# Routing in 30 dependent steps in place of 41, with the first weight split and the last projection moved

## The chip, the cores and the metric

The kernel runs on one core of a Trainium2 chip. A core has five engines that run side by side, each with its own instruction stream: TensorE (PE in the profile, its weight loads PEld) multiplies matrices into PSUM banks, VectorE (DVE) and ScalarE (ACT) do element work, GpSimd (POOL) does element work and issues gathers and scatters, SyncE (SP) issues the other transfers. They wait for each other through semaphores. The metric is the device time in microseconds (us) of one execution.

## The reference

1024 tokens (16 batches of 64) of width 512 pass through three layers, each behind a layer norm and added to the residual: a cross attention over 512 keys, a recurrent layer with cumulative sums along each batch's 64 tokens, and a mixture of 8 experts. The last one is what the change is about:

```
router_logits = x @ kernel_router            # 1024 x 8
probs   = softmax(router_logits)             # over the 8 experts
weights, indices = top_k(probs, 2)
shares  = softmax(weights)                   # over the two chosen
expert e: down_e( silu(x @ gate_e) * (x @ up_e) )
out     = sum over the two chosen experts of share * expert output
```

## The kernel before

**Precision.** Each fp32 operand of a large product is split into a rounded high part (ScalarE, `..._hi`) and a remainder (VectorE or GpSimd, `..._lo`), and a product is three matmuls: hi·hi, hi·lo, lo·hi (`split_matmul`, L1290 to L1292). A weight piece is split in halves of 128 x 2048; `piece_high` (ScalarE, L745) and `piece_rest` (VectorE, through the helper at L811) do it, and `piece_lo[n]` counts the halves that are ready.

**Stages.** Attention ends at about 620 us. The recurrent layer works in 4 steps of 256 tokens (`STEPS`); each step has two units u = 0, 1 of 256 channels. A unit ends with its mixed output, whose high part ScalarE writes (`mixed_high`, L707) and whose remainder VectorE writes (`mixed_rest`, L1049) into `o_hi` and `o_lo`; unit u owns chunks 2u and 2u+1 of the four. `second_output` multiplies the four chunks by the projection weight into the PSUM banks `swap[0]` and `swap[1]`, one for each 128 tokens (24 matmuls), VectorE adds the residual (L1058), takes the norm's statistics, GpSimd makes the reciprocal root (L470, L472), VectorE normalizes (L1074), TensorE transposes (L1453), ScalarE copies, TensorE multiplies by the router (L1460), ScalarE copies the 8 logits per token (L718, semaphore `lg_out`). The banks `swap` serve the projection, the transposes and the logits in turn. For the last step all this comes after the loop, with nothing else left to do in the layer.

**Routing.** VectorE then runs a chain of small steps on tiles of 128 x 64 (128 tokens of each of 8 token tiles, 8 experts): each goes through `link`, which raises `routing` and waits for it, so that a step starts when the one before has finished. Steps 1 and 2 are the maximum and the subtraction, ScalarE takes the exponential (`prob`), and VectorE divides by the sum, picks the first and second expert (lowest index first where equal, by `backwards` = 8 minus the index), and adds both choices into `picked`. TensorE counts: `before` (a strictly triangular matrix) times `picked` gives each token's place among the tokens of its tile, `ones` times `picked` gives the count of each tile and expert. VectorE turns the counts into places: a scan over the tiles, the number of 128-row slots that each expert needs, their running sum, each pair's slot, the slot tile it lies in (`starts_behind`, compared with 25 tile starts), its place in the tile. `at_place` and `rows_in` are one-hot and value matrices; 16 matmuls (L1497) turn them into the lists `token_of` and `result_of`, whose cast raises `routed`.

**Experts.** Behind `routed`, GpSimd gathers the rows of tile 0 (L520), TensorE transposes them, ScalarE and VectorE split them (`xgT_hi`, `xgT_lo`), and the tile loop begins: gate and up products of the first half (piece 0), of the second half (piece 1), silu on VectorE, transposes, down products (pieces 2 and 3). SyncE loads a piece of the next expert when `piece_lo` says that the one before has been split. GpSimd splits piece 0 of expert 0 itself, between the copies of the normed tokens and the first gather (L512 to L515); VectorE splits pieces 1, 2 and 3 behind the routing chain (L1267 to L1271).

**Order.** All orders are written out by hand, each engine's instructions run in the order written.

Of the kernel before, what the change touches and what calls it, by code (L numbers as in the profile page):

```python
# [5 lines left out]
P = 128  # L6
TOK, D, B, SEQ, KEYS = 1024, 512, 16, 64, 512
HEADS, DK = 16, 32
C = D // P
NT = TOK // P  # L10
# [16 lines left out]
SHARE_STEP = 18  # L27
SLOTS_STEP = 41
# [18 lines left out]
def program(nc, x, ctxT, mask, wq, bq, wk, wv, bv, wf, bf, wq1, bq1, wk1, bk1, wk2, bk2, wproj, bproj, router,  # L47
# [5 lines left out]
    with ExitStack() as stack:  # L53
# [71 lines left out]
        with ExitStack() as b_scope:  # L125
# [25 lines left out]
            prob, chosen1, chosen2, work, picked, inside, ahead, count_in = (  # L151
                state[:, size * n:size * n + size].rearrange("p (a b) -> p a b", a=8) for n in range(8))
            starts_behind = key_inv[:, 0:TOP * NT * (SLOT_TILES + 2)].rearrange("p (a t) -> p a t", t=SLOT_TILES + 2)
# [8 lines left out]
            tiles_of, tiles_to, tiles_from = (sbb(n, [P, EXPERTS], F32) for n in ("tiles_of", "tiles_to", "tiles_from"))  # L162
            slot, slot_tile, place = (sbb(n, [P, TOP, NT], F32) for n in ("slot", "slot_tile", "place"))
# [64 lines left out]
        rstd_step, rstd_done, xn_done, bf_added = sem("rstd_step"), sem("rstd_done"), sem("xn_done"), sem("bf_added")  # L228
        w_hi, w_lo, wq_split = sem("w_hi"), sem("w_lo"), sem("wq_split")
# [154 lines left out]
        def _(pool):  # L384
# [75 lines left out]
            for table, pattern in ((tile_start, [[P, SLOT_TILES + 2]]), (place_no, [[1, P]])):  # L460
# [347 lines left out]
        def _(dve):  # L808
# [275 lines left out]
            dve.wait_ge(tables_made, 12)  # L1084
# [65 lines left out]
            link(nc.vector.tensor_tensor(prob[:, :, :], prob[:, :, :], spread(col[:, :]), ALU.mult))  # L1150

            link(nc.vector.tensor_reduce(top1[:, :], prob[:, :, :], AX, ALU.max))
            link(nc.vector.tensor_tensor(work[:, :, :], prob[:, :, :], spread(top1[:, :]), ALU.is_equal))
            link(nc.vector.tensor_tensor(work[:, :, :], work[:, :, :], backwards[:, :, :], ALU.mult))
            link(nc.vector.tensor_reduce(col[:, :], work[:, :, :], AX, ALU.max))
            link(nc.vector.tensor_tensor(chosen1[:, :, :], backwards[:, :, :], spread(col[:, :]), ALU.is_equal))
            link(nc.vector.scalar_tensor_tensor(work[:, :, :], chosen1[:, :, :], -4.0, prob[:, :, :], ALU.mult, ALU.add))
            link(nc.vector.tensor_reduce(top2[:, :], work[:, :, :], AX, ALU.max))
            link(nc.vector.tensor_tensor(picked[:, :, :], work[:, :, :], spread(top2[:, :]), ALU.is_equal))
            link(nc.vector.tensor_tensor(picked[:, :, :], picked[:, :, :], backwards[:, :, :], ALU.mult))  # L1160
            link(nc.vector.tensor_reduce(col[:, :], picked[:, :, :], AX, ALU.max))
            link(nc.vector.tensor_tensor(chosen2[:, :, :], backwards[:, :, :], spread(col[:, :]), ALU.is_equal))
            link(nc.vector.tensor_tensor(picked[:, :, :], chosen1[:, :, :], chosen2[:, :, :], ALU.add))
            link(nc.vector.tensor_tensor(col[:, :], top2[:, :], top1[:, :], ALU.subtract))
            assert done[0] == SHARE_STEP
            link(nc.vector.tensor_scalar(over[:, :, :], limits[:, :, :], 0.0, None, ALU.is_gt))

            dve.wait_ge(count_mm, 1)
            link(nc.vector.tensor_copy(count_in[:, :, :], swap[1][:, 0:NT * EXPERTS].rearrange("p (i e) -> p e i", e=EXPERTS)))
            link(nc.vector.tensor_tensor_scan(ahead[:, :, :].rearrange("p e i -> p (e i)"), over[:, :, :].rearrange("p e i -> p (e i)"),  # L1170
                                              count_in[:, :, :].rearrange("p e i -> p (e i)"), 0.0, ALU.mult, ALU.add))
            link(nc.vector.tensor_tensor(over[:, :, :], limits[:, :, :], ahead[:, :, NT - 1:NT].to_broadcast([P, EXPERTS, NT]), ALU.is_lt))
            link(nc.vector.tensor_reduce(tiles_of[:, :], over[:, :, :], AX, ALU.add))

            link(nc.vector.tensor_scalar(tiles_of[:, :], tiles_of[:, :], 1.0, None, ALU.max))
# [433 lines left out]
```

## Time and profile before

| | us |
|---|---|
| median of 3 runs | 1184.95 (1182.6 to 1185.72) |
| the profiled execution | 1184.86 |
| its span, first to last instruction | 1183.1 |
| busy in the span: TensorE, VectorE, ScalarE, GpSimd | 1067.8, 905.9, 590.6, 181.3 |

A span's busy share is an average over stages with different limits: TensorE is busy 90% of the span, but the stage of this change is one in which the engines take turns. It is read from the chain of waits (what released each step that ended last) and from the timelines of the engines there. Times in a row count from the span's start. The granted clock is TensorE's: 1.00 is 2.4 GHz, 0.50 is 1.2 GHz.

### The profile page before, as it was taken

Reading aid. Unit: us, or ns where it says so; the run is one execution under the profiler, and the core shown is the slowest. Engines: PE = TensorE matmul, PEld = TensorE weight load, DVE = VectorE, ACT = ScalarE, POOL = GpSimd, SP = SyncE. Lnnn points to the kernel's source line nnn. Section 1 sums busy time; section 2 is a strip of 40 time slices with the busy share of each in tenths; the row PEclk is TensorE's granted clock in tenths of the full one; section 3 lists DMA queues with packets and bytes.
Section 4 is the critical chain, followed back from the end, with each engine's and each line's share of the span. In section 5 each row is a group of like instructions: output and inputs, shape, how many; then the busy total and the mean of one; then the engine's idle time right before and its main releaser. Section 6 shows DMA issues by size and latency. Waiting matters only on the chain.

```text
span 1183.1 us, 18095 instructions
## 1 busy us (share of the span) xinstructions
PE 1067.8 (90%) x5460; PEld 905.8 (77%) x5461; DVE 905.9 (77%) x1722; ACT 590.6 (50%) x1092; POOL 181.3 (15%) x181
## 2 busy tenths in 40 slices
PE   4999999999999999999976888745999999999991
PEld 3788888888888888888766788634788888888881
DVE  5589899998989999898978998856367765665644
ACT  3577677667767666776544223221154452452420
POOL 4511100111100111110003332231011101101100
PEclk9999999999999999999979878766999999999996
DMA  5210011110011111001012200334055555355106
GB/s 222 89 45 13 35 44 44 44 44 35 9 44 44 44 44 44 23 22 44 1 72 80 72 0 1 129 155 169 19 196 213 186 207 192 113 211 191 36 18 231
DMA packets 19443, 101.39 MB, mean 86 GB/s; under 512 B 3344, under 2 KB 3344, under 8 KB 12240
## 3 DMA queue, kind: packets, MB, share of 16 engines
q1 hardware_dynamic: 16288, 90.74, 21.3%
q0 software_dynamic: 3120, 10.23, 2.6%
q8 instruction: 17, 0.28, 0.1%
q14 instruction: 18, 0.15, 0.0%
HBM read 91.78 MB, written 9.18 MB: 85 GB/s over the span
## 4 chain that ended last, share of the span: by engine, by line
PE 73%; DVE 16%; issue 4%; ACT 4%; DMA 2%; POOL 0%; DVEq 0%; ACTq 0%; SPq 0%; POOLq 0%
PE proj L1290 10%; PE proj L1292 10%; PE proj L1291 10%; PE turn L1402 3%; PE gate L1290 3%; PE gate L1291 3%; PE gate L1292 3%; PE up L1292 3%; PE up L1291 3%; PE up L1290 3%; PE y_ps L1290 3%; PE y_ps L1292 3%; PE y_ps L1291 3%; PE mix L1346 3%; PE score L1392 2%
## 5 line engine op out<-in xcount | busy, mean ns | idle before, releaser
L811 DVE TENSOR_TENSOR w_lo<-w_raw,w_hi 128x2048 fp32r<-128x2048 f32 x46 | 104.0, 2290 | 43.2 <-ACT w_hi L745 37.9
L652 ACT ACTIVATE keys<-proj 64x512 fp32r<-64x512 f32 x128 | 75.8, 592 | 103.5 <-PE proj L1292 101.8
L417 POOL TENSOR_TENSOR qbd_lo<-qT,qbd_hi 32x256 fp32r<-32x256 f32 x64 | 48.7, 761 | 479.1 <-PE score L1393 458.6
L745 ACT ACTIVATE w_hi<-w_raw 128x2048 fp32r<-128x2048 f32 x48 | 90.0, 1910 | 51.2 <-PE y_ps L1292 29.3
L780 ACT ACTIVATE gate_tanh<-gate 128x512 f32<-128x512 f32 x38 | 22.7, 599 | 167.2 <-PE up L1292 167.2
L1290 PE MATMUL proj<-ctx_hi,wk_hi 128*128 128x512 f32 x256 | 101.7, 397 | 1.9 <-issue 0.8
L1290 PE MATMUL proj<-wv_hi,ctx_hi 128*128 128x512 f32 x256 | 102.8, 402 | 0.0
L1291 PE MATMUL proj<-wv_lo,ctx_hi 128*128 128x512 f32 x256 | 100.1, 391 | 0.0
L1291 PE MATMUL proj<-ctx_lo,wk_hi 128*128 128x512 f32 x256 | 100.1, 391 | 0.0
L1292 PE MATMUL proj<-wv_hi,ctx_lo 128*128 128x512 f32 x256 | 100.1, 391 | 0.0
L1292 PE MATMUL proj<-ctx_hi,wk_lo 128*128 128x512 f32 x256 | 100.0, 391 | 0.0
L911 DVE CUSTOM_DVE_ANT_0 soft<-score,mask_add 128x512 f32<-128x512 f32 x128 | 86.0, 688 | 18.1 <-issue 13.7
L657 ACT ACTIVATE soft<-soft,neg_max 128x512 f32<-128x512 f32 x128 | 92.2, 724 | 13.2 <-DVE neg_max L911 12.1
L811 DVE TENSOR_TENSOR keys<-proj,keys 64x512 fp32r<-64x512 f32 x128 | 88.1, 688 | 8.0 <-ACT keys L652 5.1
L661 ACT ACTIVATE pt_both<-turn 128x512 fp32r<-128x512 f32 x128 | 72.8, 596 | 37.2 <-PE turn L1402 36.8
L1224 DVE SCALAR_TENSOR_TENSOR silu<-gate_tanh,gate 128x512 f32<-128x512 f32 x38 | 26.1, 688 | 83.7 <-ACT gate_tanh L780 82.9
L811 DVE TENSOR_TENSOR pt_both<-turn,pt_both 128x512 fp32r<-128x512 f32 x128 | 86.3, 684 | 3.0 <-ACT pt_both L661 2.0
L1346 PE MATMUL mix<-pt_both,v_both 128*128 128x256 f32 x512 | 73.6, 291 | 2.2 <-DVE aT L946 2.2
L923 DVE TENSOR_SCALAR soft<-soft,row_inv 128x512 f32<-128x512 f32 x128 | 69.6, 544 | 4.5
L1346 PEld LDWEIGHTS mix<-pt_both,v_both 128*128 128x128 f32 x512 | 67.1, 191 | 7.5 <-DVE aT L946 2.4
L1402 PE MATMUL turn<-ident,soft 128*128 128x128 f32 x512 | 69.7, 275 | 0.0
L1402 PEld LDWEIGHTS turn<-ident,soft 128*128 128x128 f32 x512 | 60.8, 141 | 8.5 <-issue 0.2
(256 smaller groups left out, 2766.0 us busy)
## 6 DMA issues: line engine op xcount, KB each, us to landing
w_raw<-in_gate_up SPq DMA_DIRECT2D x16, 2048.0 KB, 7.7
ctx_raw<-in_ctxT SPq DMA_DIRECT2D x16, 1024.0 KB, 4.8
w_raw<-in_down SPq DMA_DIRECT2D x16, 1024.0 KB, 4.8
mask_raw<-in_mask SPq DMA_DIRECT2D x32, 128.0 KB, 2.5
w_raw<-results SPq DMA_DIRECT2D x8, 512.0 KB, 7.8
resid<-in_x SPq DMA_DIRECT2D x2, 1024.0 KB, 7.8
l_raw<-in_wk SPq DMA_DIRECT2D x2, 1024.0 KB, 5.8
normed_rows<-xn SPq DMA_DIRECT2D x8, 256.0 KB, 6.6
```

The lines of the kernel that those rows point to most:

```text
L652: nc.scalar.activation(keys[own, j, half, :], proj[u % 2][own, :], ACT.Copy).then_inc(kv_hi, 1)
L657: nc.scalar.activation(probs[:, j % 4, :], scores[:, j % 2, :], ACT.Exp, bias=neg_max[:, j:j + 1], scale=-1.0, accum_out=row_sum[:, j:j + ...
L661: nc.scalar.activation(pt_both[:, 0, j, :, :], turn[j % 2][:, :].rearrange("p (c n) -> p c n", c=C), ACT.Copy).then_inc(pt_hi_done, 1)
L745: nc.scalar.activation(hi, raw, ACT.Copy).then_inc(piece_hi[n], 1)
L811: return nc.vector.tensor_tensor(out_lo, whole, hi.bitcast(F32), ALU.subtract)
L911: nc.vector.tensor_tensor_reduce(out=scores[:, j % 2, :], in0=score[j % 2][:, :], in1=mask_add[:, :], scale=-SCALE, scalar=3e38, op0=ALU.a ...
L923: nc.vector.tensor_scalar(probs[:, j % 4, :], probs[:, j % 4, :], row_inv[:, j:j + 1], None, ALU.mult).then_inc(p_done, 1)
L1290: pe.matmul(out_, l_hi, r_hi, start=first, stop=False)
L1291: pe.matmul(out_, l_hi, r_lo, start=False, stop=False)
L1292: return pe.matmul(out_, l_lo, r_hi, start=False, stop=last)
L1346: last = pe.matmul(mix[k % 2][:, 256 * n:256 * n + 256], v_both[:, kt, m, :, :].rearrange("p l n -> p (l n)"), pt_both[:, :, m, kt, :], st ...
L1402: last = pe.transpose(turn[j % 2][:, P * kt:P * kt + P], probs[:, j % 4, P * kt:P * kt + P], ident[:, :])
```

## The change

Four things change. (1) Choices: the first expert comes from the logits (where the subtraction gave 0), not from the divided probabilities; the second from the undivided exponentials, where the first has exactly 1; sum and reciprocal follow behind the choices and enter only the share. (2) Counts: `picked` is kept expert by expert, a scan over the tiles (`picked_to`, cleared at each expert by `reset`) runs ahead of the counts, and three matmuls give each pair's place among all tokens and each expert's total. (3) Places: with `limits` -1 in its first column no expert has zero tiles, `tile_edge` has a 0 ahead of the running sums, both choices are multiplied and summed in one step each, and the slot's tile comes from rounding (adding and subtracting 1.5 x 2^23 x 128) in place of comparing with every start. `place_no` and `place` are both negative. (4) Moves: VectorE splits piece 0 of expert 0, ahead of the gathered tile, and piece 1 behind it; the last projection runs its first two chunks as soon as those of unit 0 and the banks are there. In the diff, removed routing lines are those printed above.

```diff
-SHARE_STEP = 18
-SLOTS_STEP = 41
+PICKED_STEP = 13
+SHARE_STEP = 16
+SLOTS_STEP = 30
+ROUNDS_TO_TILES = 1.5 * 2 ** 23 * P
...
+            pool.wait_ge(tables_made, 12)
+            nc.gpsimd.memset(limits[:, :, 0:1], -1.0).then_inc(tables_made, 1)
+            nc.gpsimd.memset(tile_edge[:, 0:1], 0.0).then_inc(tables_made, 1)
             second_norm(1, slice(NT - 1, NT))
...
             keep_normed(STEPS - 1)
-
-            for k in range(PIECE_PARTS[0]):
-                pool.wait_ge(piece_hi[0], k + 1)
-                hi, lo, raw = (piece_parts(0, part)[k] for part in (w_part_hi, w_part_lo, w_raw))
-                nc.gpsimd.tensor_tensor(lo, raw, hi.bitcast(F32), ALU.subtract).then_inc(piece_lo[0], 1)
...
-            dve.wait_ge(tables_made, 12)
+            dve.wait_ge(tables_made, 14)
...
+            nc.vector.tensor_scalar(reset[:, :, :], limits[:, :, :], 0.0, None, ALU.is_gt).then_inc(reset_made, 1)
+            dve.wait_ge(reset_made, 1)
             dve.wait_ge(lg_out, NT)
             link(nc.vector.tensor_reduce(top1[:, :], logits[:, :, :], AX, ALU.max))
             link(nc.vector.tensor_tensor(work[:, :, :], logits[:, :, :], spread(top1[:, :]), ALU.subtract))
+            link(nc.vector.scalar_tensor_tensor(tied[:, :, :], work[:, :, :], 0.0, backwards[:, :, :], ALU.is_equal, ALU.mult))
+            link(nc.vector.tensor_reduce(col[:, :], tied[:, :, :], AX, ALU.max))
+            link(nc.vector.tensor_tensor(chosen1[:, :, :], backwards[:, :, :], spread(col[:, :]), ALU.is_equal))
             dve.wait_ge(prob_exp, 1)
+            link(nc.vector.scalar_tensor_tensor(work[:, :, :], chosen1[:, :, :], -4.0, prob[:, :, :], ALU.mult, ALU.add))
+            link(nc.vector.tensor_reduce(top2[:, :], work[:, :, :], AX, ALU.max))
+            link(nc.vector.tensor_tensor(tied[:, :, :], work[:, :, :], spread(top2[:, :]), ALU.is_equal))
+            link(nc.vector.tensor_tensor(tied[:, :, :], tied[:, :, :], backwards[:, :, :], ALU.mult))
+            link(nc.vector.tensor_reduce(col[:, :], tied[:, :, :], AX, ALU.max))
+            link(nc.vector.tensor_tensor(chosen2[:, :, :], backwards[:, :, :], spread(col[:, :]), ALU.is_equal))
+            link(nc.vector.tensor_tensor(picked[:, :, :].rearrange("p e i -> p i e"), chosen1[:, :, :], chosen2[:, :, :], ALU.add))
+
+            link(nc.vector.tensor_tensor_scan(raw_flat(picked_to[:, :, :]), raw_flat(reset[:, :, :]), raw_flat(picked[:, :, :]),
+                                              0.0, ALU.mult, ALU.add))
+            assert done[0] == PICKED_STEP
             link(nc.vector.tensor_reduce(col[:, :], prob[:, :, :], AX, ALU.add))
             link(nc.vector.reciprocal(col[:, :], col[:, :]))
...
+            link(nc.vector.scalar_tensor_tensor(col[:, :], top2[:, :], -1.0, col[:, :], ALU.add, ALU.mult))
             assert done[0] == SHARE_STEP
...
             dve.wait_ge(count_mm, 1)
...
+            link(nc.vector.tensor_tensor(over[:, :, :], limits[:, :, :],
+                                         swap[1][:, 0:EXPERTS].unsqueeze(2).to_broadcast([P, EXPERTS, NT]), ALU.is_lt))
             link(nc.vector.tensor_reduce(tiles_of[:, :], over[:, :, :], AX, ALU.add))
...
+            link(nc.vector.tensor_tensor_scan(tiles_to, ones[:, 0:EXPERTS], tiles_of[:, :], 0.0, ALU.mult, ALU.add))
+
+            link(nc.vector.scalar_tensor_tensor(inside[:, :, :], tile_edge[:, 0:EXPERTS].unsqueeze(1).to_broadcast([P, NT, EXPERTS]),
+                                                float(P), swap[0][:, 0:NT * EXPERTS].rearrange("p (e i) -> p i e", e=EXPERTS),
+                                                ALU.mult, ALU.add))
+            link(nc.vector.tensor_tensor(slot_parts.rearrange("p (k n) -> p k n", k=TOP), chosen,
+                                         inside[:, :, :].rearrange("p i e -> p (i e)").unsqueeze(1).to_broadcast([P, TOP, size]),
+                                         ALU.mult))
+            link(nc.vector.tensor_reduce(raw_flat(slot[:, :, :]), slot_parts.rearrange("p (a e) -> p a e", e=EXPERTS), AX, ALU.add))
...
+            link(nc.vector.tensor_scalar(flat_at, flat_slot, (P - 1) / 2, ROUNDS_TO_TILES, ALU.subtract, ALU.add))
+            link(nc.vector.scalar_tensor_tensor(flat_place, flat_at, ROUNDS_TO_TILES, flat_slot, ALU.subtract, ALU.subtract))
+            link(nc.vector.tensor_scalar(flat_at, flat_at, ROUNDS_TO_TILES, None, ALU.subtract))
+            link(nc.vector.tensor_tensor(in_tile[:, :, :], flat_at.unsqueeze(2).to_broadcast(pairs),
+                                         tile_start[:, 0:SLOT_TILES + 1].unsqueeze(1).to_broadcast(pairs), ALU.is_equal))
...
             dve.wait_ge(xn3_kept, NT)
+            piece_rest(0, 0, None)
+            gathered_turned(0, 0)
             piece_rest(0, 1, None)
-            gathered_turned(0, 0)
...
-            second_output(STEPS - 1)
+            pe.wait_ge(lg_out, NT - 2)
+            for u in range(2):
+                pe.wait_ge(o_lo_done, 2 * STEPS - 1 + u)
+                for t in range(2):
+                    for c in range(2 * u, 2 * u + 2):
+                        last = split_matmul(swap[t][:, :], o_hi[:, c, P * t:P * t + P], o_lo[:, c, P * t:P * t + P],
+                                            wp_hi[:, c, :], wp_lo[:, c, :], c == 0, c == C - 1)
+                    if u:
+                        last.then_inc(wp_mm, 1)
...
-            pe.wait_ge(routing, SHARE_STEP - 1)
+            pe.wait_ge(routing, PICKED_STEP)
...
+            counted = swap[0][:, 0:NT * EXPERTS].rearrange("p (e i) -> p e i", e=EXPERTS)
+            pe.matmul(swap[1][:, 0:EXPERTS], ones[:, :], picked_to[:, :, NT - 1], start=True, stop=True)
+            pe.matmul(counted, before[:, :], picked[:, :, :], start=True, stop=False)
+            pe.matmul(counted[:, :, 1:NT], ones[:, :], picked_to[:, :, 0:NT - 1], start=False, stop=True).then_inc(count_mm, 1)
```

## Rows read from the trace of the kernel before

**Rows 1.** The page, part 4: the chain that ended last, by engine.
```profile
PE 73%; DVE 16%; issue 4%; ACT 4%; DMA 2%; POOL 0%; DVEq 0%; ACTq 0%; SPq 0%; POOLq 0%
```
**Rows 2.** Chain of waits in order: start us, us, what.
```profile
807.62 5.44 DMA xg<-normed_rows,token_of
```
**Rows 3.** Stretches: length; busy us (instructions) of five engines; granted clock; DMA.
```profile
758.00:763.50 5.50, 5.38 (x24) 5.05 (x24) 5.26 (x7) 1.45 (x4) 2.95 (x2) 0.50 0.97 344
815.70:821.00 5.30, 5.21 (x12) 4.18 (x13) 4.35 (x2) 0.00 (x0) 0.00 (x0) 0.50 0.98 411
```
**Rows 4.** Timeline, TensorE, last projection, 1st and 15th matmul: start, us, what, idle.
```profile
767.17 0.76 PE L1290 MATMUL swap<-wp_hi,o_hi 128*128 128x512 f32 x1 [3.79 <-DVE o_lo L1049]
...
773.28 0.39 PE L1292 MATMUL swap<-wp_hi,o_lo 128*128 128x512 f32 x1
```
**Rows 5.** Timeline, VectorE and ScalarE, around the last projection.
```profile
751.77 0.69 DVE L1049 SCALAR_TENSOR_TENSOR o_lo<-mixed_out,o_hi 128x512 fp32r<-128x512 f32 x1
...
763.42 0.18 ACT L718 ACTIVATE logits<-swap 128x8 f32<-128x8 f32 x1 [1.53 <-PE swap L1460]
...
766.34 0.69 DVE L1049 SCALAR_TENSOR_TENSOR o_lo<-mixed_out,o_hi 128x512 fp32r<-128x512 f32 x1 [0.69 <-ACT o_hi L707]
...
775.78 0.69 DVE L1058 TENSOR_TENSOR resid<-swap,resid 128x512 f32<-128x512 f32 x1 [2.42 <-PE swap L1292]
```
**Rows 6.** Stretches: first routing step to the counts, from there to at_place.
```profile
785.14:794.59 9.45, 1.12 (x4) 0.93 (x4) 7.62 (x19) 4.07 (x4) 5.00 (x2) 0.50 0.33 111
794.59:801.33 6.74, 0.00 (x0) 0.00 (x0) 6.05 (x20) 0.00 (x0) 0.00 (x0) 0.50 0.37 157
```
**Rows 7.** Timeline, VectorE, routing steps.
```profile
786.13 0.22 DVE L1148 TENSOR_REDUCE col<-state 128x8 f32<-128x64 f32 x1 [0.39 <-ACT state L762]
...
786.63 3.60 DVE L1150 TENSOR_TENSOR state<-state,col 128x64 f32<-128x64 f32 x1
...
790.51 0.22 DVE L1153 TENSOR_TENSOR state<-state,top 128x64 f32<-128x64 f32 x1
...
793.35 0.17 DVE L1164 TENSOR_TENSOR col<-top 128x8 f32<-128x8 f32 x1
...
794.59 0.23 DVE L1169 COPY state<-swap 128x64 f32<-128x64 f32 x1 [0.85 <-PE swap L1491]
...
798.15 0.57 DVE L1191 TENSOR_TENSOR key_inv<-slot,tile_start 128x400 f32<-128x400 f32 x1
...
799.34 0.17 DVE L1194 SCALAR_TENSOR_TENSOR place<-slot_tile,slot 128x16 f32<-128x16 f32 x1
```
**Rows 8.** Timelines, ScalarE, GpSimd and TensorE: what runs beside the routing steps.
```profile
766.21 3.69 ACT L745 ACTIVATE w_hi<-w_raw 128x2048 fp32r<-128x2048 f32 x2
...
781.16 8.98 POOL L515 TENSOR_TENSOR w_lo<-w_raw,w_hi 128x2048 fp32r<-128x2048 f32 x2
...
785.94 3.69 ACT L745 ACTIVATE w_hi<-w_raw 128x2048 fp32r<-128x2048 f32 x2
...
793.37 0.69 PE L1490 MATMUL swap<-state,before 128*128 128x64 f32 x2 [8.47 <-DVE state L1163]
793.85 0.64 PE L1491 MATMUL swap<-state,ones 128*128 128x64 f32 x2
```
**Rows 9.** Timelines, VectorE and TensorE, first expert tile.
```profile
807.27 4.49 DVE L811 TENSOR_TENSOR w_lo<-w_raw,w_hi 128x2048 fp32r<-128x2048 f32 x2
...
815.56 4.49 DVE L811 TENSOR_TENSOR w_lo<-w_raw,w_hi 128x2048 fp32r<-128x2048 f32 x2
...
823.80 0.39 PE L1290 MATMUL gate<-w_hi,xgT_hi 128*128 128x512 f32 x1
...
824.63 0.69 DVE L1224 SCALAR_TENSOR_TENSOR silu<-gate_tanh,gate 128x512 f32<-128x512 f32 x1 [4.58 <-ACT gate_tanh L780]
```
**Rows 10.** Timeline, GpSimd, behind the tables.
```profile
627.83 0.24 POOL L438 TENSOR_SCALAR rstd<-meanvar 128x1 f32<-128x1 f32 x1 [3.31 <-DVE meanvar L969]
```
**Rows 11.** Timeline, ScalarE, first split of a piece of expert 1.
```profile
857.43 1.92 ACT L745 ACTIVATE w_hi<-w_raw 128x2048 fp32r<-128x2048 f32 x1 [0.64 <-issue]
```

More of the change, by code:

```diff
@@ L150, in program @@
             size = NT * EXPERTS
-            prob, chosen1, chosen2, work, picked, inside, ahead, count_in = (
+            prob, chosen1, chosen2, work, tied, inside, picked, picked_to = (
                 state[:, size * n:size * n + size].rearrange("p (a b) -> p a b", a=8) for n in range(8))
-            starts_behind = key_inv[:, 0:TOP * NT * (SLOT_TILES + 2)].rearrange("p (a t) -> p a t", t=SLOT_TILES + 2)
+            chosen = state[:, size:3 * size].rearrange("p (k n) -> p k n", k=TOP)
+            slot_parts = key_inv[:, 0:TOP * size]
             in_tile = key_sum[:, 0:TOP * NT * (SLOT_TILES + 1)].rearrange("p (a t) -> p a t", t=SLOT_TILES + 1)
@@ L161, in program @@
             expert_f = sbb("expert_f", [P, SLOT_TILES + 1], F32)
-            tiles_of, tiles_to, tiles_from = (sbb(n, [P, EXPERTS], F32) for n in ("tiles_of", "tiles_to", "tiles_from"))
-            slot, slot_tile, place = (sbb(n, [P, TOP, NT], F32) for n in ("slot", "slot_tile", "place"))
+            tiles_of, tile_edge = sbb("tiles_of", [P, EXPERTS], F32), sbb("tile_edge", [P, EXPERTS + 1], F32)
+            tiles_to, reset = tile_edge[:, 1:EXPERTS + 1], sbb("reset", [P, EXPERTS, NT], F32)
+            slot, tile_at, place = (sbb(n, [P, TOP, NT], F32) for n in ("slot", "tile_at", "place"))
             row_token, row_result = (sbb(n, [P, TOP, NT], F32) for n in ("row_token", "row_result"))
@@ L459, in _ @@
                                allow_small_or_imprecise_dtypes=True).then_inc(tables_made, 1)
-            for table, pattern in ((tile_start, [[P, SLOT_TILES + 2]]), (place_no, [[1, P]])):
+            for table, pattern in ((tile_start, [[P, SLOT_TILES + 2]]), (place_no, [[-1, P]])):
                 nc.gpsimd.iota(table[:, :], pattern=pattern, base=0, channel_multiplier=0,
@@ L1153, in _ @@
[L1153 to L1163, printed above, removed]
@@ L1180, in _ @@
-            link(nc.vector.scalar_tensor_tensor(ahead[:, :, :], tiles_from[:, :].unsqueeze(2).to_broadcast([P, EXPERTS, NT]),
-                                                float(P), ahead[:, :, :], ALU.mult, ALU.add))
-            link(nc.vector.tensor_tensor(inside[:, :, :], swap[0][:, 0:NT * EXPERTS].rearrange("p (i e) -> p i e", e=EXPERTS),
-                                         ahead[:, :, :].rearrange("p e i -> p i e"), ALU.add))
-            for k, chosen in enumerate((chosen1, chosen2)):
-                link(nc.vector.tensor_tensor(work[:, :, :], chosen[:, :, :], inside[:, :, :], ALU.mult))
-                link(nc.vector.tensor_reduce(slot[:, k, :], work[:, :, :], AX, ALU.add))
@@ L1189, in _ @@
-            pairs = [P, TOP * NT, SLOT_TILES + 2]
-            flat_slot, flat_tile, flat_place = (raw_flat(a[:, :, :]) for a in (slot, slot_tile, place))
-            link(nc.vector.tensor_tensor(starts_behind[:, :, :], flat_slot.unsqueeze(2).to_broadcast(pairs),
-                                         tile_start[:, :].unsqueeze(1).to_broadcast(pairs), ALU.is_ge))
-            link(nc.vector.tensor_reduce(flat_tile, starts_behind[:, :, 1:SLOT_TILES + 2], AX, ALU.add))
-            link(nc.vector.scalar_tensor_tensor(flat_place, flat_tile, -float(P), flat_slot, ALU.mult, ALU.add))
@@ new lines, in _ @@
+            link(nc.vector.tensor_tensor(slot_parts.rearrange("p (k n) -> p k n", k=TOP), chosen,
+                                         inside[:, :, :].rearrange("p i e -> p (i e)").unsqueeze(1).to_broadcast([P, TOP, size]),
+                                         ALU.mult))
+            link(nc.vector.tensor_reduce(raw_flat(slot[:, :, :]), slot_parts.rearrange("p (a e) -> p a e", e=EXPERTS), AX, ALU.add))
+            pairs = [P, TOP * NT, SLOT_TILES + 1]
+            flat_slot, flat_place, flat_at = (raw_flat(a[:, :, :]) for a in (slot, place, tile_at))
```

22 lines of the change are left out of this document (3 added, 19 removed).

## The prediction

> **What bounds the kernel now.** The chain of waits comes first: over the whole span TensorE holds 73% of it and VectorE 16% [rows 1]. The change touches only the stretch between the second layer's last tokens and the first expert tile, about 763 to 824 us, so the chain is read there, then the timeline of each engine. The chain runs: last half of `o_lo` on VectorE, projection on TensorE, residual and norm, transposes and router logits, some forty small VectorE steps, the slot matmuls, the gather of tile 0 (5.44 us [rows 2]), its transposes, the first gate product. Nothing works ahead of it: TensorE has 4 matmuls in the 9.45 us to the counts and none in the next 6.74 [rows 6]. A microsecond taken from this chain is one from the span, if nothing else holds tile 0. From tile 0 on the order of work per tile is unchanged.
>
> **The projection that starts early.** Now its first matmul waits for the second half of `o_lo` (766.34 + 0.69 = 767.03) and starts at 767.17 [rows 4, 5]. The first half of `o_lo` was written at 751.77 + 0.69 [rows 5]. After the change 12 of the 24 matmuls need that half alone, and the copy of router logits out of the same two banks, which ends at 763.42 + 0.18 = 763.60 [rows 5]. With the 0.14 us that the start took after `o_lo`, they begin at 763.74, 3.43 us earlier. At the low clock the spacing is (773.28 - 767.17)/14 = 0.436 us [rows 4], so the twelve last 5.2 us, to 769.0, when the other half has long been there: no second wait. What the 3.43 us become hangs on the clock. The granted clock is 0.50 (1.2 GHz) up to 763.5, though TensorE was busy 5.38 of 5.50 us with small router matmuls [rows 3]; in the projection the matmuls fell to 0.39 us each about 6 us after the start; tile 0 ran at 0.50 for its first 5.3 us and had 0.39 by 823.80 [rows 3, 4, 9]. From 773.28 on ten matmuls and their drain took 775.78 - 773.28 = 2.5, 0.25 each [rows 4, 5]. Ends of the range: the clock stays low (24 x 0.436 = 10.5 us, end 774.2 + 0.1, gain 1.5); it is high at once (the first half is done by 767, the second runs from 767.1 for 12 x 0.25, end 770.1, gain 5.7). I take the same rise as now: the block moves as a whole, **gain 3.4**. Bank 0 is now finished 6 matmuls before bank 1 and not 12; 6 x 0.25 = 1.5 us still covers its 0.69 us addition. The added wait for the logits' copy holds back nothing but the projection.
>
> **The steps up to the counts.** Now 785.14 to 794.59: 9.45 us, 19 steps [rows 6]. A 64-element step repeats every (793.35 - 790.51)/11 = 0.258 us [rows 7]. The choice of the first expert goes from the sum of exponentials (786.13, behind ScalarE's exponential [rows 7]) through the division that takes 3.60 us [rows 7]. That one is 0.22 of work and 3.38 of something else: GpSimd runs its two halves of the weight split from 781.16 for 8.98 us, to 790.14, and the step ends at 790.23 [rows 7, 8]. After the change the first choice comes straight from the logits, three steps behind the subtraction, which ends 0.39 before the sum, at 785.74 [rows 7]; the eight steps from the sum to `chosen1` go. These, with the wait, lasted to 791.54 (four steps of 0.258 after 790.51), 5.80 us; the three last 0.77. The exponential, there at 786.13, is not waited for at 786.51. Saved 5.03. One scan over 64 elements is added here and one goes behind the counts: they cancel. Added besides: a third pair of count matmuls. A pair follows the one before by 793.85 - 793.37 = 0.48 [rows 8]: +0.48. (From below it could be 0, since the new first pair has 8 columns; from above 0.64, a whole pair [rows 8].) Sum, reciprocal and share (3 steps, 0.7 us) stand under the counts, which take 793.37 to 794.59 now: free. **Gain 5.03 - 0.48 = 4.5.** The `picked` addition writes with a stride; no row has that, and I take it at the plain 0.26, with +0.3 as upper end.
>
> **The steps behind the counts.** Now 6.74 us and 20 steps up to `at_place` [rows 6]. Gone, beside the scan: the copy (0.23 + 0.03) [rows 7], three small steps (limit of one, two subtractions: 0.21 + 0.21 + 0.26, the small by the 16-element row 0.17 + 0.04 [rows 7]), one of the two steps that add up the base (0.26). Two products and two sums over 64 become one of each over 128 elements: 4 x 0.26 = 1.04 against 2 x 0.33 (between 0.22 for 64 and 0.57 for 400 elements [rows 7]), 0.38 less. The compare over 400 elements (0.57 + 0.04), its sum (taken as the same), the 16-element step: 1.43, against three 16-element steps, 0.63: 0.80 less. Sum 0.26 + 0.68 + 0.26 + 0.38 + 0.80 = **2.4**. Left as they are: `in_tile`, two `rows_in`, two `at_place`, the slot matmuls, two casts, the gather. Routing together 6.9; bounds 6.0 (0.3 for `picked`, 0.1 on each of four new broadcast forms, 0.16 for the third pair) and 7.5 (that pair free).
>
> **The split moved from GpSimd to VectorE.** Its two halves now run right after `routed`, in the place where the two of the next weight piece stand now (807.27 for 4.49), so the gather's issue has the same company as before [rows 9]. Piece 1's halves go behind `xgT_lo`, and pieces 2 and 3 behind them: from 815.56, four times 2.2 to 2.29 in place of two [rows 9]. In the clock of the profile before, piece 1 is ready at 820.05; its gate product starts at 823.80: 3.75 us spare. The last split ends at about 824.5; the next VectorE work, `silu`, starts at 824.63 [rows 9]: nothing, or some tenths, which piece 1's 24 matmuls (6 us at 0.25) cover before anything waits for `silu`. Cost 0; if the cover were gone, 4.5. SyncE's load of expert 1's first piece, released by this split, moves from 790 to behind it; ScalarE touches that piece first at 857.43 [rows 11], over 40 us behind its new start, and behind it in SyncE's order stand only loads of the same kind, which keep their places; the gather of tile 1 now meets this load where it met that of the next piece.
>
> **Small additions.** Two memsets on GpSimd in the tables; behind them GpSimd waits 3.31 us for VectorE's mean [rows 10], so they are hidden, and VectorE's wait for the tables' raised count stands behind that same mean. `reset` stands in VectorE's idle time before the logits. Cost 0.
>
> **Sum.** 3.4 + 4.5 + 2.4 = 10.3. The profiled execution took 1184.86 us (span 1183.1 and 1.8 around it), within 0.1 of the median 1184.95, so nothing is corrected: 1184.86 - 10.3 = **1174.6 us**.
>
> **Rivals.** (a) The projection starts early but at the low clock to its end: gain 1.5 in place of 3.4, 1176.5. For: router matmuls alone kept the clock at 0.50 [rows 3]; against: both dense stretches ran at the high clock within 8 us. (b) The 3.4 us stall isn't GpSimd's: ScalarE copies a weight half from 785.94 for 3.69 [rows 8], and if that holds VectorE's two-input steps, another is held: 1178.0. Against: the step ended 0.09 behind GpSimd and 0.6 behind ScalarE, and `o_lo` at 766.34 ran its 0.69 beside another such ScalarE copy, from 766.21 [rows 5, 8]. The Trainium skill (SBUF — State Buffer, Who interferes with whom) has VectorE share a port pair with GpSimd alone; by that rule this rival's chance would be nothing. (c) VectorE's four splits behind `xgT_lo` are late for gate or `silu`: one piece uncovered, 4.5 us, 1179.1. Against: 3.75 us spare. (d) It doesn't do what it says: tile 0 comes to hang on another wait of the gather, the store of the last normed tokens, and the routing's gain is waited away. GpSimd had copied them by 781.16, when its next work began [rows 8], so stores may take 26 us now and 19 after the change (777.8 to 797.3) unseen. Gain near the projection's alone, at most 3.4: 1181.5 to 1185. (e) Slower: TensorE's clock. Tile 0 runs its first 12 matmuls at 0.50 [rows 3]; each further matmul at the low clock costs 0.436 - 0.23 = 0.2 us. If, after a differently spaced routing, the clock rose only 52 matmuls later (tile 1), the gain is gone; past 70 later, it is slower by over 0.3%: a whole tile more gives 1189. Against: both dense starts in the rows had it back within 8 us.
>
> **How the numbers follow.** Forecast 0.72, (a) 0.08, (b) 0.06, (c) 0.05, (d) 0.05, (e) 0.04. The forecast's own bounds: projection 1.5 to 5.7 and routing 6.0 to 7.5 give 7.5 to 13.2, not both at their ends together, and the runs themselves lie 3 us apart: 1171.5 to 1178.2, which takes in (a) and (b). A measurement here tells about 0.3% (3.6 us) from no change. Faster: forecast, (a), (b), (c), 0.91; same (d) 0.05; slower (e) 0.04.
>
> **What would show it.** Projection: first matmul about 0.1 us behind the logits' copy, end 3.4 earlier; wrong if its second half waits or the clock stays low. Routing: no VectorE step over 1.3 us, some 5.3 us from first maximum to the counts' release and 4.0 from there to `at_place`; wrong if one is held again. Split: gate of piece 1 without a wait for `w_lo`; wrong if TensorE or `silu` waits there. The rest from `routed` to the end should last as before within half a microsecond; if it grew, the step at fault is the tail that I took as unchanged.

## The result and the profile after

The changed kernel takes 1174.11 us (median of 6 runs, 1173.33 to 1175.64) where the kernel before takes 1183.49 beside it (6 runs, 1182.6 to 1185.72): ratio 0.992, 95% interval 0.9907 to 0.9932. Five more runs of the same code (`after_again`) gave 1174.12 and 0.9905 (0.9888 to 0.9921). The forecast was 1174.6. The medians lie 9.4 us apart here and 10.8 in `after_again` (1184.92 before), where a gain of 10.3 was forecast. The profiled execution took 1175.64 us, with a span of 1173.9.

Part 4 of its page, the chain that ended last by engine:

```profile
PE 74%; DVE 14%; issue 4%; ACT 4%; DMA 2%; POOL 0%; DVEq 0%; ACTq 0%; SPq 0%; POOLq 0%
```

VectorE's share of the chain fell from 16% [rows 1] to 14% (15% in the profile of `after_again`, called the second below). Then stretches of the changed kernel, with the columns of [rows 3] (length; busy us and instructions of TensorE, its weight loads, VectorE, ScalarE and GpSimd; granted clock; DMA share and GB/s): the projection, the steps to the counts, those behind them, and the first 24 products of tile 0 and of tile 1:

```profile
764.54:771.67 7.13, 7.10 (x24) 5.43 (x24) 3.29 (x5) 4.24 (x3) 0.00 (x0) 0.80 0.49 172
781.36:786.47 5.11, 1.53 (x6) 1.35 (x6) 3.60 (x16) 3.95 (x4) 0.00 (x0) 0.50 0.00 0
786.47:790.50 4.03, 0.00 (x0) 0.00 (x0) 3.61 (x13) 0.00 (x0) 0.00 (x0) 0.50 0.01 2
804.95:812.11 7.16, 7.16 (x25) 5.84 (x25) 7.16 (x4) 0.00 (x0) 0.00 (x0) 0.76 0.83 300
820.53:827.73 7.20, 7.20 (x24) 5.71 (x25) 0.47 (x1) 0.00 (x0) 0.00 (x0) 0.76 0.10 38
```

The 19 steps of 9.45 us [rows 6] are now 16 of 5.11, and the 20 of 6.74 are 13 of 4.03. The second profile has 8.56 us for the projection, at a granted clock of 0.65, and 5.56 for tile 1, at 1.00:

```profile
763.53:772.09 8.56, 8.52 (x24) 6.45 (x24) 3.31 (x5) 4.23 (x3) 0.00 (x0) 0.65 0.55 205
805.22:813.22 8.00, 8.00 (x25) 6.38 (x25) 8.00 (x4) 0.00 (x0) 0.00 (x0) 0.67 0.84 317
821.63:827.19 5.56, 5.56 (x24) 4.56 (x25) 0.47 (x1) 0.00 (x0) 0.00 (x0) 1.00 0.02 6
```

The whole stretch, us, from the start of the second half of `o_lo` to the end of tile 1's first 24 products, each stage worked out from starts in the timelines:

| stage, up to | before | after | after_again | change forecast |
|---|---|---|---|---|
| last residual addition | 9.44 | 4.45 | 5.87 | -3.4 |
| first routing step | 9.36 | 9.69 | 9.53 | 0 |
| counts | 9.45 | 5.11 | 5.12 | -4.5 |
| `at_place` | 6.74 | 4.03 | 4.03 | -2.4 |
| `result_of` (routed) | 5.21 | 5.20 | 5.22 | 0 |
| tile 0's first product | 9.24 | 9.25 | 9.23 | 0 |
| its 24 products | 8.02 | 7.16 | 8.00 | 0 |
| tile 1's first product | 8.42 | 8.42 | 8.41 | 0 |
| its 24 products | 5.57 | 7.20 | 5.56 | 0 |
| **sum** | **71.45** | **60.51** | **60.97** | **-10.3** |

So the stretch is 10.9 and 10.5 us shorter. The first profile's span fell by 9.2 only, because code ahead of the stretch, which the change leaves alone but for its small additions, took 0.88 us longer in that execution, and the code behind it 0.86; in the second profile these differ from before by -0.12 and -0.30. Over all profiles below but one the stretch began between 765.9 and 767.2: such differences are chance of the execution, and from here on kernels are compared by the stretch, and by the ratio where it can tell.

The routing's timelines in the changed kernel (start, us, engine, line, what, idle before): the first step, `picked`, its scan, the three pairs of count matmuls, the step released by them, and the product and sum over 128. Several of the routing's tiles lie in one buffer, which the rows call `state`:

```profile
781.36 0.22 DVE L1148 TENSOR_REDUCE top<-logits 128x8 f32<-128x64 f32 x1 [4.78 <-ACT logits L719]
...
784.19 0.27 DVE L1160 TENSOR_TENSOR state<-state 128x64 f32<-128x64 f32 x1
784.49 0.29 DVE L1162 TENSOR_TENSOR_SCAN state<-reset,state 128x64 f32<-128x64 f32 x1
...
784.84 0.59 PE L1494 MATMUL swap<-state,ones 128*128 128x8 f32 x2 [3.80 <-DVE state L1162]
785.29 0.67 PE L1495 MATMUL swap<-state,before 128*128 128x64 f32 x2
785.75 0.62 PE L1496 MATMUL swap<-state,ones 128*128 128x56 f32 x2
...
786.47 0.22 DVE L1171 TENSOR_TENSOR value_sum<-limits,swap 128x64 f32<-128x64 f32 x1 [1.00 <-PE swap L1496]
...
787.45 0.29 DVE L1179 TENSOR_TENSOR key_inv<-state 128x128 f32<-128x128 f32 x1
787.77 0.28 DVE L1182 TENSOR_REDUCE slot<-key_inv 128x16 f32<-128x128 f32 x1
```

No step is long any more; the 3.60 us of L1150 [rows 7] has no successor.

### The profile page after: what moved, and what is told of

The parts are those of the page before. It is cut to its first block, busy times and chain, and to the rows that moved or that the text cites. A ratio compares the mean times of both kernels' runs of the same rounds, so it can differ in the third digit from the quotient of the medians.

```text
span 1173.9 us, 18092 instructions
## 1 busy us (share of the span) xinstructions
PE 1067.7 (91%) x5462; PEld 905.2 (77%) x5463; DVE 904.1 (77%) x1714; ACT 590.8 (50%) x1092; POOL 172.7 (15%) x181
## 4 chain that ended last, share of the span: by engine, by line
PE 74%; DVE 14%; issue 4%; ACT 4%; DMA 2%; POOL 0%; DVEq 0%; ACTq 0%; SPq 0%; POOLq 0%
PE proj L1286 10%; PE proj L1288 10%; PE proj L1287 10%; PE turn L1398 3%; PE gate L1286 3%; PE gate L1287 3%; PE gate L1288 3%; PE up L1288 3%; PE up L1286 3%; PE up L1287 3%; PE y_ps L1286 3%; PE y_ps L1288 3%; PE y_ps L1287 3%; PE mix L1342 3%; PE score L1388 2%
## 5 line engine op out<-in xcount | busy, mean ns | idle before, releaser
L812 DVE TENSOR_TENSOR w_lo<-w_raw,w_hi 128x2048 fp32r<-128x2048 f32 x48 | 108.4, 2289 | 44.2 <-ACT w_hi L746 38.9
```

The costliest lines, as they stand in the source:

```text
L812: return nc.vector.tensor_tensor(out_lo, whole, hi.bitcast(F32), ALU.subtract)
```

## Experiments: what held the division

The theory is the prediction's: GpSimd's split, which reads two inputs from SBUF, holds back a VectorE step that also reads two until GpSimd's current half is done. The rival is ScalarE's copy of a weight half. Four kernels tell them apart.

`no_act_copy`, the kernel before with that copy behind the exponential of the shares:

```
-            piece_high(0, 1, None)
             act.wait_ge(routing, SHARE_STEP)
             nc.scalar.activation(share[:, 1, :], col[:, :], ACT.Exp).then_inc(share_exp, 1)
+            piece_high(0, 1, None)
```

> The kernel before with ScalarE's copy of piece 1 put behind the share's exponential, so that nothing runs on ScalarE beside the division; GpSimd's split stays. Theory (GpSimd holds it): the division still takes about 3.6 us and ends within 0.1 us of GpSimd's second half. Rival (ScalarE's copy holds it): 0.22 us, and the counts are released 3.4 us earlier.

One run, 1186.08 us. Timelines of VectorE, GpSimd and ScalarE:

```profile
787.31 3.57 DVE L1150 TENSOR_TENSOR state<-state,col 128x64 f32<-128x64 f32 x1
...
781.84 8.96 POOL L515 TENSOR_TENSOR w_lo<-w_raw,w_hi 128x2048 fp32r<-128x2048 f32 x2
...
794.32 3.69 ACT L745 ACTIVATE w_hi<-w_raw 128x2048 fp32r<-128x2048 f32 x2
```

The division is as long without the copy, and ends at 790.88, 0.08 behind GpSimd's 790.80. The rival is out. In the changed kernel, too, such a copy runs from 782.03 for 3.69 us beside the routing steps, and none of them is held.

`split_only`, the kernel before with the split moved as in the change and nothing else:

```
-            for k in range(PIECE_PARTS[0]):
-                pool.wait_ge(piece_hi[0], k + 1)
-                hi, lo, raw = (piece_parts(0, part)[k] for part in (w_part_hi, w_part_lo, w_raw))
-                nc.gpsimd.tensor_tensor(lo, raw, hi.bitcast(F32), ALU.subtract).then_inc(piece_lo[0], 1)
...
             dve.wait_ge(xn3_kept, NT)
-            piece_rest(0, 1, None)
+            piece_rest(0, 0, None)
             gathered_turned(0, 0)
+            piece_rest(0, 1, None)
```

> The kernel before with one part of the change: the first weight's split goes from GpSimd to VectorE. Theory (GpSimd's split holds the division of the exponentials): the division takes 0.22 us in place of 3.60, first routing step to the counts' release about 6.1 us in place of 9.45, tile 0 without a wait for a split; the kernel is 3.4 us faster (0.997 of before), give or take 1.5 for TensorE's clock. Rival (ScalarE's copy beside it holds it): the division still takes about 3.5 us, the time is that of before.

1180.8 us (4 runs), ratio 0.9954 (0.9936 to 0.9971). VectorE's timeline:

```profile
785.99 0.22 DVE L1145 TENSOR_TENSOR state<-state,col 128x64 f32<-128x64 f32 x1
```

3.38 us are gone from this step and the steps to the counts take 5.94 where they took 9.45. What the prediction called "3.38 of something else" was GpSimd's split. The other 0.13 us come from the subtraction, which met the end of GpSimd's first half: in the kernel before it took 0.35 us, to 785.75, 0.10 behind that half (781.16 + 4.49), and here 0.22. The reciprocal that follows it was not held. VectorE's timeline before:

```profile
785.40 0.35 DVE L1146 TENSOR_TENSOR state<-logits,top 128x64 f32<-128x64 f32 x1
...
786.39 0.20 DVE L1149 RECIPROCAL col<-col 128x8 f32<-128x8 f32 x1
```

`no_split`, the changed kernel with the split back on GpSimd (the diff above, reversed):

> The changed kernel with the split given back to GpSimd, all else as changed. Theory: GpSimd's two halves now run from about 777 to 786 us, beside the 13 first routing steps, and a step with two inputs in SBUF is held until the second half ends: one step of 3.5 to 4.3 us, the kernel about 4 us slower than the changed one (about 1178). Rival (the new steps do not meet it, the division alone was prone to it): no step over 0.6 us, same time as the changed kernel.

1176.77 us (4 runs), ratio 0.9926 (0.991 to 0.9943); its stretch is 64.75, 4.0 more than the mean of the two profiles of the change (the ratio's interval overlaps the change's own, so the 4.0 us rest on the stretch). VectorE and GpSimd:

```profile
781.76 4.44 DVE L1155 SCALAR_TENSOR_TENSOR state<-state,backwards 128x64 f32<-128x64 f32 x1
...
777.12 9.00 POOL L523 TENSOR_TENSOR w_lo<-w_raw,w_hi 128x2048 fp32r<-128x2048 f32 x2
```

There is no division here, and the step that now meets GpSimd's second half is held in its place, to 786.20 beside GpSimd's 786.12.

`proj_only`, the kernel before with the early first half of the projection alone:

```
-            second_output(STEPS - 1)
+            pe.wait_ge(lg_out, NT - 2)
+            for u in range(2):
+                pe.wait_ge(o_lo_done, 2 * STEPS - 1 + u)
+                for t in range(2):
+                    for c in range(2 * u, 2 * u + 2):
...
```

> The kernel before with the projection's early first half alone. Theory: its first matmul starts 0.1 us behind the copy of the logits and the end comes 3.4 us earlier if the clock rises as long after the start as before (6 us), about 5 us if it rises after 3 as in the changed kernel's profile: 0.996 to 0.997 of before. Rival (the clock stays low to the end of the block): 1.5 us, not to be told from before.

1181.28 us (5 runs), ratio 0.9964 (0.9949 to 0.9979).

```profile
781.09 4.55 DVE L1146 TENSOR_TENSOR state<-logits,top 128x64 f32<-128x64 f32 x1
...
786.52 0.23 DVE L1150 TENSOR_TENSOR state<-state,col 128x64 f32<-128x64 f32 x1
...
776.59 8.96 POOL L515 TENSOR_TENSOR w_lo<-w_raw,w_hi 128x2048 fp32r<-128x2048 f32 x2
```

Now the subtraction is held, for a whole half of the split (its second half starts at 776.59 + 4.48 = 781.07), and the division runs in 0.23. The price of the same split is 3.5, 4.2 or 4.3 us, by where the routing meets it: the early projection alone lost 0.82 us of its own gain to a longer hold (10.27 to the counts in place of 9.45). The Trainium skill (SBUF — State Buffer, Who interferes with whom) states that a VectorE instruction with two SBUF inputs contends with a GpSimd instruction that reads SBUF, and that one with at most one SBUF input, outside VectorE's 2-port performance modes, does not. These traces agree: subtraction, division and `scalar_tensor_tensor` were held (4.55, 3.60, 4.44), while the maximum, the sum and the reciprocal beside the split in the kernel before kept their 0.22 and 0.20.

## Experiments: do the parts add up

`after_again` is the changed kernel unaltered.

> The changed kernel once more, unaltered, as the measure for the others on this chip and for what TensorE's clock does from one execution to the next. Theory (the 24 projection matmuls last 7.1 to 8.6 us and the first 24 of tile 0 last 7.1 to 8.0, as the clock happens to rise): 0.992 of before, the vector steps between the first routing step and the list's cast the same to 0.1 us (5.11, 4.03, 5.20), the blocks on TensorE not. Rival (the short projection belongs to the early start): 7.1 us again.

Its numbers stand above: the routing repeats to 0.02 us, the stages on TensorE do not, and the projection's 8.56 us rule out that its 7.13 belong to the early start.

`no_proj`, the changed kernel with the last projection as before (the last diff, reversed); `no_routing`, the kernel before with the projection and the split changed, and its own 41 steps.

> The changed kernel with the last projection back behind both halves of o_lo, as before the change; all else as changed. Theory (the three parts save independent stretches and add up): the block lasts as before (about 8.6 from its first matmul) and begins about 2.6 us later than in the changed kernel, so the time is 3 to 4 us above it: 1177 to 1178, ratio to the kernel before about 0.9935; steps to the counts 5.1, behind them 4.0, no step held, since GpSimd splits nothing. Rival (what the early start saves is taken back where the clock rises, here or in the first expert tile): within 1.5 us of the changed kernel, 1174 to 1175.5.

> The kernel before with the early projection and the moved split, but with its own routing in 41 steps. Theory: the two parts add up (4.3 and 3.6 us alone): about 1177 where the kernel before takes 1184.9, ratio 0.9935; steps to the counts 5.9, behind them 6.7; so that the rewritten steps are worth about 3 us of the whole change beyond the stall. Rival (the parts overlap, as the stall's length depends on where the projection lets the routing begin): 1179.5 or more.

`no_proj`: 1178.18 us (4 runs), ratio 0.9943 (0.9926 to 0.996); `no_routing`: 1176.45 (4 runs), 0.992 (0.9901 to 0.9939). The stretches, against 71.45 before and 60.51 or 60.97 after:

| kernel | stretch | to residual | to counts | to `at_place` | 24 products, tile 0, tile 1 |
|---|---|---|---|---|---|
| `split_only` | 66.80 | 8.57 | 5.94 | 6.74 | 7.53, 5.58 |
| `proj_only` | 68.89 | 5.11 | 10.27 | 6.74 | 7.10, 7.21 |
| `no_split` | 64.75 | 5.83 | 9.33 | 4.02 | 7.66, 5.57 |
| `no_proj` | 64.09 | 7.97 | 5.13 | 4.03 | 7.22, 7.20 |
| `no_routing` | 63.87 | 4.40 | 5.95 | 6.73 | 7.22, 7.20 |

The rewritten steps are worth 5.95 + 6.73 - 5.11 - 4.03 = 3.5 us, the split 3.5 alone (9.45 - 5.94) and 4.2 beside the other two, the early projection 3.1 to 3.6 of the stretch beside the other two and 2.6 alone. The rival that the parts eat each other holds only where the early projection meets GpSimd's split, in `proj_only`, by the 0.82 us of the longer hold. The ratio of `no_routing` lies within that of the full change; only the place shows its 3.5 us.

## Experiment: is the moved split covered

`double_split`, the changed kernel with piece 1 split twice on VectorE, which adds 4.4 us of work:

```
-            piece_rest(0, 1, None)
+            for k, (hi, lo, raw) in enumerate(zip(*(piece_parts(1, part) for part in (w_part_hi, w_part_lo, w_raw)))):
+                dve.wait_ge(piece_hi[1], k + 1)
+                rest(lo, raw, hi).then_inc(reset_made, 1)
+                dve.wait_ge(reset_made, 2 + k)
+                rest(lo, raw, hi).then_inc(piece_lo[1], 1)
```

> The changed kernel with VectorE's split of piece 1 done twice over (4.4 us more VectorE work behind the gathered tile), which uses up the spare time. Theory (the moved split is covered with 2.9 to 3.7 us to spare): TensorE's second gate product of tile 0 waits 0.7 to 1.5 us for the split and the kernel loses that much. Rival (it is not covered at all): the whole 4.4 us. Rival (tile 0 has far more cover): nothing.

One run, 1178.13 us, 4.0 above the changed kernel's median, where 0.7 to 1.5 was expected. First the changed kernel (VectorE, then TensorE's 25th product), then this one:

```profile
804.73 8.88 DVE L812 TENSOR_TENSOR w_lo<-w_raw,w_hi 128x2048 fp32r<-128x2048 f32 x4
813.54 0.68 DVE L1219 SCALAR_TENSOR_TENSOR silu<-gate_tanh,gate 128x512 f32<-128x512 f32 x1
...
812.11 0.39 PE L1286 MATMUL gate<-w_hi,xgT_hi 128*128 128x512 f32 x1
```

```profile
804.74 13.54 DVE L812 TENSOR_TENSOR w_lo<-w_raw,w_hi 128x2048 fp32r<-128x2048 f32 x6
...
813.93 0.50 PE L1290 MATMUL gate<-w_hi,xgT_hi 128*128 128x512 f32 x1 [0.94 <-DVE w_lo L812]
```

In the changed kernel the product of piece 1 waits for nothing. Its two splits end at about 804.73 + 8.88/2 = 809.2, so 2.9 us are spare. With twice the work a wait of 0.94 us appears and tile 1's first product comes 0.86 us later still behind it (0.16 in the products between, 0.70 in a longer wait for tile 1's `xgT_lo`, 2.63 for 1.94). Beyond these, tile 1's 24 products took 7.19, 1.63 more than in `after_again`: the clock, and not the split. The cover is real and about 3 us deep.

## Experiments: the clock around the routing

The stages that did not repeat are TensorE's. Unused matmuls (128 x 512, into a free bank) in its waits ask whether they depend on what it does there. `warm_gate` puts 4 behind the slot matmuls; `warm_all` puts 5 ahead of the transposes that precede the last projection, and 4, 3, 4 and 6 behind that projection, the router, the counts and the slots; `warm_between` adds 5 between the halves of the last projection; `warm_fit` has 3 there and 4 behind the slots. All add work that nothing reads.

```
+            def warm(n):
+                for _ in range(n):
+                    pe.matmul(keys1[0][:, :], ident[:, :], resid[:, 0, :], start=True, stop=True)
```

> The changed kernel with four matmuls of 128 x 512 into an unused bank (their values are not used) put on TensorE between the slot matmuls and the gathered tile, where it idles 7 us. Theory (the low granted clock at tile 0's start costs 0.2 us for each of its first 8 to 12 matmuls): tile 0's first 24 matmuls last 5.5 us in place of 7.2 to 8.0, its four transposes 0.6 in place of 1.1; 2 to 3 us faster than the changed kernel. Rival (the clock does not rise with them, or they end late): no gain, or up to 1 us lost.

> The changed kernel with such unused matmuls in every idle stretch of TensorE from the last projection to tile 0: 5 ahead of the transposes of step 2, 4 behind the projection, 3 behind the router, 4 behind the counts, 6 behind the slots. Theory (clock 1.00 all through): projection ends about 1 us earlier, its transposes 0.9, counts 0.5, slot matmuls about 1, tile 0 2 to 3 us shorter: about 5 us faster than the changed kernel (0.988 of before). Rival: where the clock is low all the same, the unused matmuls (1.7 us each then) run into the next work and the kernel is slower by up to 3 us.

> The kernel with unused matmuls in all five waits, and five more between the two halves of the last projection, where it stood idle for 2.5 us and went on at the low clock. Adds unused work only. Theory (the clock stays up where TensorE does not stop): the second half runs 12 matmuls at 0.23 to 0.25 apart, from 767.5 to 770.5, residual 1.6 us earlier, time 1.3 to 2 us under the 1169.2 of the kernel without them, 1167.5. Rival (the clock falls there whatever TensorE does, as it fell during unused matmuls behind the slots): the second half again 4.4 us long, 1169 to 1170.

> The kernel with unused matmuls in all waits, cut to the length of two of them: three between the halves of the last projection (one took 0.89 us at the high clock, the wait 2.51), four behind the slots in place of six. Adds unused work only. Theory (it is the length of the unused work that ate the gain of the five): second half of the projection from about 767.6 (0.1 behind o_lo) at 0.23 apart, block's end 1.5 us earlier than with six and none; behind the slots nothing late at the low clock; 1166.5 to 1168. Rival (the clock falls elsewhere instead, as in the first two expert tiles): 1168.5 to 1170, with tile 0 or tile 1 at 7.2 us in place of 5.6.

| kernel | us (runs) | ratio, 95% | stretch | to residual | to first step | tile 0, tile 1 |
|---|---|---|---|---|---|---|
| `after_again` | 1174.12 (5) | 0.9905 (0.9888 to 0.9921) | 60.97 | 5.87 | 9.53 | 8.00, 5.56 |
| `warm_gate` | 1170.64 (4) | 0.9886 (0.9871 to 0.9901) | 59.20 | 5.25 | 9.67 | 5.55, 7.20 |
| `warm_all` | 1169.24 (4) | 0.9865 (0.985 to 0.988) | 55.58 | 5.28 | 7.59 | 7.17, 5.57 |
| `warm_between` | 1168.3 (4) | 0.9863 (0.9837 to 0.9888) | 55.11 | 5.31 | 7.59 | 5.59, 5.56 |
| `warm_fit` | 1168.48 (4) | 0.9857 (0.9841 to 0.9874) | 55.33 | 5.06 | 7.77 | 5.56, 7.19 |

`warm_gate`, two stretches: tile 0 at the full clock from its first product, and tile 1 not:

```profile
801.48:807.03 5.55, 5.55 (x24) 4.61 (x25) 5.55 (x3) 0.00 (x0) 0.00 (x0) 1.00 0.93 375
815.45:822.65 7.20, 7.20 (x25) 5.70 (x25) 0.47 (x1) 0.00 (x0) 0.00 (x0) 0.76 0.32 131
```

Its stretch is 1.3 to 1.8 us shorter than the change's; 2 to 3 were expected. The rest of its profile's lower time came from ahead of the stretch, which began at 763.45 there and where its code is the changed kernel's. `warm_all` gains where short products used to run at the low clock: router logits in 1.95 us for 3.58, and 1.07 and 1.45 for the two halves of the slots where the change takes 1.90 and 1.88. Tile 0, expected 2 to 3 us shorter, took 7.17, and in the projection it gained nothing:

```profile
767.54 0.79 PE L1286 MATMUL swap<-wp_hi,o_hi 128*128 128x512 f32 x1 [2.51 <-DVE o_lo L1050]
...
777.39 1.95 PE L1456 MATMUL swap<-router_sb,x3T 128*128 128x8 f32 x16 [0.23 <-ACT x3T L714]
```

The first half ran early at the full clock, TensorE stood for 2.51 us, and the second half began again at 0.63 us each. `warm_between` filled that wait, at 0.89 us for one unused matmul:

```profile
765.09 4.45 PE L1462 MATMUL keys<-resid,ident 128*128 128x512 f32 x10
768.98 0.79 PE L1286 MATMUL swap<-wp_hi,o_hi 128*128 128x512 f32 x1
769.61 0.40 PE L1287 MATMUL swap<-wp_lo,o_hi 128*128 128x512 f32 x1
```

The second half runs fast, but starts 1.3 us behind `o_lo` (767.0 + 0.69), in the queue of the unused work, where my expectation had 767.5. `warm_fit` has less of it and gains nothing that the runs can tell: its first half met the low clock again, so that the second began at 767.84, still 1.0 behind `o_lo` (766.14 + 0.69), and its tile 1 met it too. That is its rival's outcome. All four beat the kernel before, and the three that fill most waits also beat the changed one: 1168.3 to 1169.2 us. So part of the low clock in this stretch hangs on what TensorE does in its waits; in which block it is met instead is not settled by these runs.

## Why the prediction came out

That 1174.6 was met within 0.5 us is in part luck. In the first profile the projection gave 1.6 us more than forecast and tile 0 took 0.86 less, while the steps from the residual to the routing took 0.33 more, tile 1 1.63 and the code outside the stretch 1.74. These cancel in good part; the routing's own two terms together were met to 0.2 us.

**The early projection.** Its first matmul starts at 764.54, 0.05 behind the logits' copy (764.31 + 0.18) and 2.68 ahead of `o_lo`'s second half, where it stood 0.83 behind it [rows 4, 5]: 3.51 us earlier, forecast 3.43. The second half did not wait. The step "I take the same rise as now: the block moves as a whole" failed in the first profile and held in the second. First the one of `after`, TensorE and the last residual addition, then TensorE in that of `after_again`:

```profile
767.26 0.48 PE L1286 MATMUL swap<-wp_hi,o_hi 128*128 128x512 f32 x1
767.58 0.40 PE L1287 MATMUL swap<-wp_lo,o_hi 128*128 128x512 f32 x1
...
771.67 0.69 DVE L1059 TENSOR_TENSOR resid<-swap,resid 128x512 f32<-128x512 f32 x1 [0.67 <-PE swap L1288]
```

```profile
768.82 0.63 PE L1286 MATMUL swap<-wp_hi,o_hi 128*128 128x512 f32 x1
769.25 0.50 PE L1287 MATMUL swap<-wp_lo,o_hi 128*128 128x512 f32 x1
769.59 0.40 PE L1288 MATMUL swap<-wp_hi,o_lo 128*128 128x512 f32 x1
```

Matmul 8 is the first fast one in `after` and matmul 15 in `after_again`, so the term was 5.0 us in the one and 3.6 in the other, where 3.4 was forecast; the bounds 1.5 to 5.7 hold both. The Trainium skill (TensorE: Matmul & The Clock Gate, Part 1: The HAM clock gate (the "warmup" mystery)) says the same of kernels in general: the number of slow matmuls at a start varies from run to run, and one shouldn't fit to one count. By that the term was a range from the outset, which the traces bear out.

**The steps up to the counts.** 4.34 against 4.5. The scan that the text cancelled against the one behind stands here, so the same sum says 5.28 us for this stage and 4.0 for the next, the figures named as its test; measured 5.11 and 4.03. Together 7.05 against 6.9, of which 3.5 is the split's hold and 3.5 the steps. The third pair follows by 0.46 (785.75 - 785.29), forecast 0.48; `picked` took 0.27, near the plain step.

The rule from the Trainium skill (PSUM — Partial Sum Buffer, Specifications (TRN2)) on patterns that are not contiguous does not show here: the pair that writes 56 words, seven of every eight, took 0.62 us, the contiguous pair of 64 words in the kernel before 0.64 [rows 8]; in `warm_all`, at a granted clock of 1.00, pairs of these two shapes took 0.38 and 0.41. The measurement decides: the half microsecond was not lost.

**Behind the counts.** The step over 128 repeats after 0.32 us (787.77 - 787.45), forecast 0.33; 2.71 for the stage, or 2.4 and the scan's 0.3.

**The split** cost nothing, as forecast: four parts from 804.73 on where two ran from 815.56 [rows 9]. The spare was 2.9 us and not 3.75, since tile 0's products took 0.86 less in that profile. `silu` started at 813.54, 0.6 us behind its input (ScalarE's `gate_tanh` ended at 812.91), the "some tenths" that nothing waited for.

**What was to stay.** From `result_of` to the gate product 9.25 where it was 9.24: the gather met no other wait and took 5.45 us for 5.44 [rows 2], so rival (d) is out:

```profile
796.78 5.45 DMA xg<-normed_rows,token_of
```

But "the rest from `routed` to the end should last as before within half a microsecond" failed in the first profile: 1173.9 - 795.70 = 378.2 against 376.6, and 376.2 in the second. The step at fault is the tail taken as unchanged, and in it tile 1: rival (e) in small, 1.63 us, by the price of its own row (about 8 matmuls at 0.2); tile 0's 0.86 less and the 0.86 more behind the stretch cancel. It came in `after` and not in `after_again`, though the code is the same and TensorE had waited 1.94 us ahead of that tile in both. That it took 5.57 in the profile of before could not tell which it would be.

## What to carry to other kernels

A small step that is many times its row's usual length should be looked for in the timelines of the other engines by its end: which of them ends within 0.1 us of it names the suspect, and taking that work away is the test, since the hold moves to the next step with two SBUF inputs when the first is shifted. A chain of dependent small steps can be forecast to a few tenths from the spacing of such steps, while a term that hangs on TensorE's clock needs a range, of 0.8 to 1.6 us for each start here. Compare variants over the stretch they touch, when runs differ by as much elsewhere.

## What was not expected of the hardware

The same kernel had 7 or 14 slow matmuls in its projection, 7.16 or 8.00 us for tile 0 and 7.20 or 5.56 for tile 1. In tile 1 of the first profile the clock fell in the midst of dense products, after 1.94 us of waiting ahead of the tile:

```profile
822.00:825.40 3.40, 3.40 (x10) 2.61 (x9) 0.00 (x0) 0.00 (x0) 0.00 (x0) 0.51 0.00 0
825.40:828.00 2.60, 2.60 (x14) 2.13 (x13) 0.00 (x0) 0.07 (x1) 0.00 (x0) 0.99 0.00 0
```

TensorE was busy all of these 3.4 us at 0.51, the 1.2 GHz level, and had been at 1.00 for the 6 products ahead. In the five profiles without unused work ahead of the projection in which tile 0 took 7.22 us or less, tile 1 took 7.2, and in the five where tile 0 took 7.5 to 8.0, tile 1 took 5.6. Whether the two hang together is not shown, and it stays open: `double_split` (8.97 with its wait, then 7.19), `warm_all` (7.17, then 5.57) and `warm_between` (5.59, then 5.56) have it otherwise.
